# Attention and feed-forward kernel: full-size products of a pair placed first, maximum products spread two to a beat

**Profiler page.** One profiled execution on the slowest core, in us unless ns is written; L12 is line 12 of the kernel. 1 busy time (PEld: TensorE's weight loads), 2 busy tenths in 40 slices (PEclk: granted clock), 3 DMA queues, 4 the chain that ended last, 5 costly groups with the idle time before them and its releaser, 6 DMA issues.

```text
span 1503.6 us, 27153 instructions
## 1 busy us (share of the span) xinstructions
PE 1436.5 (96%) x9481; PEld 554.2 (37%) x9481; DVE 911.2 (61%) x1511; ACT 743.0 (49%) x847; POOL 1142.5 (76%) x567
## 2 busy tenths in 40 slices
PE   4799999999999999999999999999999999998686
PEld 2233333333333333333333333333333333333354
DVE  5655555665665555665665555666665555665674
ACT  3355544545545554455555555455555554445354
POOL 5388788778877778778887778778787778778373
PEclk8799999999999999999999999999999999999899
DMA  4000000010000000010000000010000000001001
GB/s 138 6 8 22 22 23 17 6 36 21 21 21 21 21 21 21 1 35 22 21 21 21 21 21 21 1 34 21 21 21 21 21 21 21 10 7 33 0 22 36
DMA packets 43215, 34.14 MB, mean 23 GB/s; under 512 B 20784, under 2 KB 38320, under 8 KB 43184
## 3 DMA queue, kind: packets, MB, share of 16 engines
q1 hardware_dynamic: 41376, 31.39, 8.3%
q10 hardware_dynamic: 1808, 2.36, 0.5%
HBM read 22.81 MB, written 2.35 MB: 17 GB/s over the span
## 4 chain that ended last, share of the span: by engine, by line
PE 90%; DVE 4%; POOL 2%; ACT 2%; issue 2%; DMA 1%; ACTq 0%; SPq 0%; POOLq 0%; DVEq 0%
PE ps L814 31%; PE ps L796 22%; PE ps L776 11%; PE ps L801 7%; PE ps L730 6%; PE ps L833 4%; PE ps L825 4%; PE ps L737 3%; DVE tile_max L1019 1%; ACT x_split L655 1%; PE ps L942 1%; POOL rstd L502 1%; DMA x_tok<-in_L_attn_x_dram 1%; POOL x_split L515 0%; POOL x_split L518 0%
## 5 line engine op out<-in xcount | busy, mean ns | idle before, releaser
L481 POOL TENSOR_TENSOR prob_sum<-prob_sum,probs 128x1024 f32<-128x1024 f32 (+1 forms) x384 | 918.7, 2392 | 245.2 <-ACT probs L593 222.8
L593 ACT ACTIVATE probs<-ps 128x1024 f32<-128x1024 f32 x512 | 517.1, 1024 | 530.6 <-PE ps L801 527.2
L1019 DVE TENSOR_REDUCE tile_max<-ps 128x1 f32<-128x512 f32 x1024 | 630.6, 682 | 183.4 <-PE ps L776 182.0
L814 PE MATMUL ps<-probs,v_slot 128*64 128x512 f32 x2048 | 495.5, 605 | 1.0 <-ACT o_raw L600 1.0
L776 PE MATMUL ps<-k_hi,q_hi 64*128 64x512 f16 x1024 | 202.4, 392 | 16.1 <-DVE tile_max L1019 14.6
L814 PEld LDWEIGHTS ps<-probs,v_slot 128*64 128x64 f32 x2048 | 127.5, 136 | 229.6 <-issue 200.8
L1007 DVE SCALAR_TENSOR_TENSOR q_lo<-ps,q_hi 128x1024 f16<-128x1024 f32 x32 | 39.2, 1224 | 277.8 <-ACT q_hi L560 277.8
L796 PE MATMUL ps<-q_hi,k_hi 64*128 64x512 f16 x1024 | 195.2, 378 | 4.3 <-DVE y_tok L1049 4.0
L801 PE MATMUL ps<-m_tile,ones 64*128 64x512 f16 x1024 | 194.5, 376 | 1.2 <-DMA m_tile<-max_rows 1.2
L796 PE MATMUL ps<-q_lo,k_hi 64*128 64x512 f16 x1024 | 194.5, 376 | 0.0
L796 PE MATMUL ps<-q_hi,k_lo 64*128 64x512 f16 x1024 | 194.5, 376 | 0.0
(11 more groups left out here) (91 smaller groups left out, 827.9 us busy)
## 6 DMA issues: line engine op xcount, KB each, us to landing
row_inv<-inv_dram SPq DMA_DIRECT2D x62, 256.0 KB, 3.9
w_slot<-w_split SPq DMA_DIRECT2D x31, 192.0 KB, 4.0
x_tok<-in_L_attn_x_dram SPq DMA_DIRECT2D x4, 512.0 KB, 13.6
x_slot<-x_split SPq DMA_DIRECT2D x4, 512.0 KB, 2.9
wp_slot<-in_L_attn_w_proj_dram SPq DMA_DIRECT2D x32, 64.0 KB, 3.6
out_dram<-x_split SPq DMA_DIRECT2D x8, 256.0 KB, 2.3
m_tile<-max_rows SPq DMA_DIRECT2D x64, 2.0 KB
sum_t<-row_sum SPq DMA_DIRECT2D x62, 4.0 KB, 2.0
```

Source lines behind the costliest of these rows:

```text
L481: pool.tensor_tensor(tot, a, probs[:, kt, heads, :], ALU.add).then_inc(summed, 1)
L593: act.activation(probs[:, step % KT, :, :], ring_of(f"S{step}").rearrange("p (h n) -> p h n", h=2), ACT.Exp).then_inc(exped, 1)
L814: mm = pe.matmul(o_ps[ROWS[h], :], v_slot[p.parity][:, kt, ROWS[h]], probs[:, kt, h, :], start=kt == 0, stop=kt == KT - 1)
L1019: dve.tensor_reduce(tile_max[:, h * KT + m // 2, m % 2:m % 2 + 1], side_bank[(2 * m + h) % 3], AX_X, ALU.max).then_inc(row_max, 1)
```

**Timings so far.**

- median of 3 runs: 1511.39 us (1508.43 to 1512.63)
- the profiled execution: 1505.46 us, span 1503.6 us
- PE (TensorE) busy: 1436.5 us, 96% of the span
- POOL (GpSimd) busy: 1142.5 us, 76%
- DVE (VectorE) busy: 911.2 us, 61%
- ACT (ScalarE) busy: 743.0 us, 49%
- exponential of a step, ACT L593: x512, 1024 ns each
- reduce of half a maximum couple, DVE L1019: x1024, 682 ns each
- low half of k or q, DVE L1007: x32, 1224 ns each
- adding y, DVE L1049: x31, 1224 ns each
- chain that ended last: PE 90%, DVE 4%, the rest 2% or less each
- granted clock, slices 2 to 38: 9 tenths or more of full speed

**Reference program.**

```python
q, k, v = (split_heads(x @ w) for w in (w_q, w_k, w_v))      # (4, 16, 1024, 64)
attn = softmax(einsum('bnqd,bnkd->bnqk', q, k) * 64 ** -0.5)
o = einsum('bnqk,bnkd->bnqd', attn, v)                      # heads joined again: (4, 1024, 1024)
y = layernorm(o @ w_proj + b_proj + x, eps=1e-6) * ln_gamma + ln_beta
x = layernorm(x + y)
h = silu(x @ wg.T) * (x @ wu.T)                             # wg, wu, wd: integers / 127
x = layernorm(x + h @ wd.T)
```

**Change tried.** In a pair, TensorE now makes the k, q and v projections of the next pair and the output projection of the pair two behind in one block, ahead of the first score step; they stood in beats 0, 1 and 5. The 16 maximum couples stand in all 8 beats: one in beat 0, three in beat 4, two in each of the others, one of them ahead of the first score step and one behind the second. The last two probability steps of a pair are weighed at its own end, behind steps 12 and 13 and the turning of the maxima, where before they were weighed in beat 0 of the next pair. The spread of the row sums moves from beat 4 to beat 3. VectorE adds y ahead of the first maximum, and inverts and normalises one pair behind rather than two; the last pair's order of work is changed to fit.

```diff
@@ -214,11 +214,11 @@
         out_free = [sem(f"out_free{s}") for s in range(2)]
         LAST = PAIRS - 1
 
-        MAX_AT = {1: (0, 1, 2), 2: (0, 1, 2), 3: (0, 1, 2), 4: (0, 1, 2), 5: (0, 1), 6: (0, 1)}
+        MAX_AT = {0: (0,), 1: (0, 2), 2: (0, 2), 3: (0, 2), 4: (0, 1, 2), 5: (0, 2), 6: (0, 2), 7: (0, 2)}
         assert sum(len(at) for at in MAX_AT.values()) == MAXJ
-        K_AT, V_AT, SPREAD_AT, O_AT, TURN_AT = 0, 1, 4, 5, 6
-        RING_USERS = ["S0", "S1", "K", "S2", "S3", "V", "S4", "S5", "S6", "S7", "S8", "S9", "SPREAD", "S10", "S11",
-                      "O", "S12", "S13", "S14", "S15"]
+        SPREAD_AT = 3
+        RING_USERS = ["K", "V", "O", "S0", "S1", "S2", "S3", "S4", "S5", "S6", "S7", "SPREAD", "S8", "S9", "S10", "S11",
+                      "S12", "S13", "S14", "S15"]
 
         def ring_of(user):
             return ring_ps[RING_USERS.index(user) % 2]
@@ -404,8 +404,6 @@
             place_max(0)
             for p in range(PAIRS):
                 n = p + 1
-                if p >= 2:
-                    spread_inverse(p - 2)
                 if n + 1 <= LAST:
                     sp.wait_ge(v_proj, n)
                     fetch_w(n + 1)
@@ -419,9 +417,9 @@
                     sp.dma_start(x_slot[:, :, :], x_split[:, (n + 1) // PB, :, :]).then_inc(x_here, 16)
                 if p >= 1:
                     fetch_sums(p - 1)
+                    spread_inverse(p - 1)
                 if n <= LAST:
                     place_max(n)
-            spread_inverse(LAST - 1)
             fetch_wp(LAST)
 
 
@@ -552,15 +550,15 @@
                 act.wait_ge(x_turned, b + 1)
                 act.activation(x_split[:, b, 0, :], x_ps[b], ACT.Copy).then_inc(x_high, 1)
 
-            def keep_q(n, first=False):
+            def keep_q(n):
 
                 act.wait_ge(q_proj, n.times(1, 1))
+                act.activation(q_hi[n.parity][:, :], side, ACT.Copy, scale=Q_SCALE).then_inc(q_high, 1)
+
+            def keep_k(n, src, first=False):
+                act.wait_ge(k_proj, n.times(1, 1))
                 if not first:
                     act.wait_ge(scores, n.times(STEPS, -STEPS))
-                act.activation(q_hi[n.parity][:, :], side, ACT.Copy, scale=Q_SCALE).then_inc(q_high, 1)
-
-            def keep_k(n, src):
-                act.wait_ge(k_proj, n.times(1, 1))
                 act.activation(k_hi[n.parity][:, :], src, ACT.Copy, scale=1 / W_SCALE).then_inc(k_high, 1)
 
             def keep_v(n, src, first=False):
@@ -610,9 +608,9 @@
             split_x(0)
             split_w(1)
             split_w(2)
-            keep_q(start, True)
+            keep_q(start)
             split_x(1)
-            keep_k(start, side)
+            keep_k(start, side, True)
             keep_v(start, side, True)
             split_x(2)
             split_x(3)
@@ -628,24 +626,22 @@
             def pair(p, behind, last):
                 n, q = p.step(1), p.step(-1)
                 first = behind == 0
+                if not last:
+                    keep_k(n, ring_of("K"), first)
+                    keep_q(n)
+                    keep_v(n, ring_of("V"), first)
                 for beat in range(KT):
-                    if beat == 7 and not last:
-                        keep_max_rows(n)
                     exp(p, 2 * beat, first, last)
                     if beat == 5:
                         keep_o(p, 0, behind < 2)
                     exp(p, 2 * beat + 1, first, last)
-                    if beat == 0 and not last:
-                        keep_q(n, first)
-                        keep_k(n, ring_of("K"))
-                    if beat == 0 and behind:
-                        keep_o(q, 1, False)
-                    if beat == 1 and not last:
-                        keep_v(n, ring_of("V"), first)
-                    if beat == 4 and behind:
+                    if beat == SPREAD_AT and behind:
                         keep_sum(q, ring_of("SPREAD"), behind == 1)
                     if beat == 5 and last:
                         first_norm(Pair(act, 0, 0))
+                if not last:
+                    keep_max_rows(n)
+                keep_o(p, 1, False)
 
             def apply(g, k, dst, src, done):
 
@@ -694,7 +690,6 @@
             end = Pair(act, LAST // 2, LAST % 2)
             turn_kept(Pair(act, 0, 0))
             first_norm(Pair(act, 0, 1))
-            keep_o(end, 1, False)
             act.wait_ge(summed_late, 2 * ADDS)
             act.wait_ge(summed, 2 * ADDS * PAIRS)
             keep_sum(end, side, False)
@@ -757,8 +752,6 @@
                     pe.wait_ge(exped, p.times(STEPS, int(before[1:]) + 1))
 
             def project_q(n):
-                pe.wait_ge(w_here[n.parity], n.second(16, 16))
-                pe.wait_ge(x_here, n.batch(16, 16))
                 pe.wait_ge(row_max, n.times(2 * MAXJ))
                 project(w_slot[n.parity], x_slot, 0, side, q_proj)
 
@@ -872,46 +865,40 @@
             def pair(p, behind, last):
                 n, q, r = p.step(1), p.step(-1), p.step(-2)
                 absent = (("K", "V") if last else ()) + (() if behind else ("SPREAD",)) + (() if behind == 2 else ("O",))
+                if not last:
+                    pe.wait_ge(w_here[n.parity], n.second(16, 16))
+                    pe.wait_ge(x_here, n.batch(16, 16))
+                    ring_free(p, "K", absent)
+                    project(w_slot[n.parity], x_slot, 1, ring_of("K"), k_proj)
+                    project_q(n)
+                    ring_free(p, "V", absent)
+                    project_values(w_slot[n.parity], x_slot, ring_of("V"))
+                if behind == 2:
+                    ring_free(p, "O", absent)
+                    project_o(r, ring_of("O"))
                 m = 0
                 for beat in range(KT):
                     for gap in range(3):
-                        if gap < 2 and gap in MAX_AT.get(beat, ()) and not last:
+                        if gap in MAX_AT[beat] and not last:
                             max_tiles(n, m)
                             m += 1
                         if gap < 2:
                             score(p, 2 * beat + gap, absent)
-                        elif gap in MAX_AT.get(beat, ()) and not last:
-                            max_tiles(n, m)
-                            m += 1
-                    if beat == K_AT and not last:
-                        project_q(n)
-                        ring_free(p, "K", absent)
-                        project(w_slot[n.parity], x_slot, 1, ring_of("K"), k_proj)
-                    if beat == V_AT and not last:
-                        ring_free(p, "V", absent)
-                        project_values(w_slot[n.parity], x_slot, ring_of("V"))
-                    if beat == O_AT and behind == 2:
-                        ring_free(p, "O", absent)
-                        project_o(r, ring_of("O"))
-                    if beat == 7 and last:
-                        project_o(q, side)
                     if beat == SPREAD_AT and behind:
                         ring_free(p, "SPREAD", absent)
                         spread_sum(q, ring_of("SPREAD"))
-                    if beat == 0:
-                        if behind:
-                            weigh(q, STEPS - 2)
-                            weigh(q, STEPS - 1)
-                    else:
+                    if beat:
                         weigh(p, 2 * beat - 2, behind == 0)
                         weigh(p, 2 * beat - 1, behind == 0)
-                    if beat == TURN_AT and not last:
-                        turn_max(n)
+                if not last:
+                    turn_max(n)
+                weigh(p, STEPS - 2)
+                weigh(p, STEPS - 1)
+                if last:
+                    project_o(q, side)
 
             over_pairs(pe, pair, lambda p: pair(p, 2, True))
             end = Pair(pe, LAST // 2, LAST % 2)
-            weigh(end, STEPS - 2)
-            weigh(end, STEPS - 1)
 
             def project_end(half):
 
@@ -1066,22 +1053,23 @@
             def pair(p, behind, last):
                 n, q, r = p.step(1), p.step(-1), p.step(-2)
 
+                part_k(n, ring_of("K"))
                 part_q(n)
-                part_k(n, ring_of("K"))
+                if behind == 2:
+                    add_y(r, ring_of("O"))
                 for m in range(MAXJ):
                     max_tiles(n, m)
-                    if m == 2 and behind == 2:
-                        norm_o(r)
-                    if m == 13 and behind == 2:
-                        add_y(r, ring_of("O"))
+                    if m == 9 and behind:
+                        invert(q, behind == 1)
+                    if m == 13 and behind:
+                        norm_o(q, behind == 1)
                 join_max(n)
-                if behind:
-                    invert(q, behind == 1)
 
             def last_pair(p):
 
                 q, r = p.step(-1), p.step(-2)
                 g0, g1 = Pair(dve, 0, 0), Pair(dve, 0, 1)
```

(11 more changed lines are left out.)

**Effect.** Change in run time: +1.2%.

The changed kernel takes 1527.71 us (median of 4 runs, 1527.65 to 1530.17) against 1511.09 us in the runs beside it; the ratio is 1.0125 with a 95% interval of 1.0113 to 1.0137. It is slower by 16.6 us. The span of its profiled execution is 1525.9 us, 22.3 us more than the 1503.6 us of before; the larger difference comes from the kernel before, whose profiled execution was the shortest of all its runs.

What follows compares the result with a forecast made beforehand. TensorE was taken to set the pace: net 0.8 us a pair times 30 adds 24 us, the ends take off 6.5, so 1511.4 us becomes 1529, marked down to 1524 us; 8 in 10 between 1502 and 1537.

Steps and rivals of the forecast that it cites:

- maximum 15: Late in a pair: normalising o (2.05 us) stands behind maximum 13, so this maximum waits for its bank, 0.35 us.
- TensorE sets the pace: In the loop TensorE never stands idle, a pair takes 42.18 us; work unchanged, only changeovers and new waits count.
- Fewer changeovers: Around the maxima, a weighing block's entry and exit, and the four gathered full-size blocks: 0.2 us a pair saved.
- Three waits of 1.0 us together: In each pair TensorE newly waits for adding y, an exponential and a maximum's bank: 0.35, 0.3 and 0.35 us.
- the adding of y at score step 1: The second score step takes the output projection's buffer and waits until y is added: 0.35 us with the weight load.
- the exponential at score step 3: Step 3 waits for the exponential of step 1, 1.02 us long, with no weighing between: 0.3 us.
- No other waits: In the loop the prediction counted three added waits of TensorE and no more.
- Net 0.8 us a pair: In the loop, waits of 1.0 us less 0.2 us saved; times 30 pairs it is 24 us.
- The end of the last pair: The weighing goes first, so the last pair no longer idles 5.03 us for o_norm ahead of its projection: minus 5 us.
- the start: At the kernel's start the front block covers the fetch of the first maxima: minus 1.5 us.
- The strongest way to the other side: VectorE and ScalarE hand over quickly, three waits vanish, 0.2 us a pair and the end are gained: 1499 us; faster 0.22.
- The range and the mark-down: Sum 1529 us, lowered to 1524 us since each wait may prove shorter; 8 in 10 between 1502 and 1537 us.

**Why the prediction was right, and where only its sum was.**

The prediction was 1524 us, with slower the likeliest side; the kernel took 1527.7 us. The mechanism was right in its main line (new waits outweigh what is saved), but three of its terms were not, and that the sum came out near is luck. The main cause of the slowdown is new waits of TensorE in every pair of heads, 2.34 us together, against 1.4 us saved: a pair grew from 42.14 to 43.12 us, 27.3 us over 28 pairs. The two largest waits, for ScalarE's copy of o and at the last of the 16 maximum couples (maximum 15), make up 1.3 us; with both taken out, by moving one ScalarE copy and one VectorE multiplication in their queues, the kernel took 1489.9 us, 1.3% below the kernel before.

Point by point:

- *TensorE sets the pace and the work stays the same, so only changeovers and waits count.* Right, but for one thing: the profile of the kernel before lists no wait of TensorE in the loop, yet ten times a pair a maximum started 0.1 us late because VectorE had not freed its PSUM bank. The prediction took this for a changeover.
- *Fewer changeovers (a product behind one of another kind, 0.1 us) save 0.2 us a pair.* The worst term: 1.4 us were saved. The step that failed was to take the 0.31 us of a maximum behind a score step for the price of changing products. It is mostly the price of a weight load (0.10 us) that can't run ahead because VectorE frees the bank too late; with two couples to a beat it is free in time (0.21 us), and 0.8 us a pair go. Putting the maxima back to three a beat brought 0.76 us of it back at those places (0.20 to 0.96 us a pair); the time grew by only 10.3 us, since a wait of the spread (the product that spreads the row sums) went away with it. Gathering the full-size products gave another 0.5 us.
- *Three waits of 1.0 us together.* All three are there: the adding of y at score step 1 with 0.48 us (predicted 0.35), the exponential at score step 3 with 0.27 (0.3), maximum 15 with 0.62 (0.35). The last was sized with 2.05 us for VectorE's normalising of o; it took 2.46 us, for it waits for the addition that GpSimd is in.
- *No other waits* (the prediction counts three). Wrong by two. The weighing of step 8 waits 0.67 us for ScalarE's copy of the first half of o, which stands behind the exponential of step 10. Before, the output projection (2.0 us) stood ahead of that weighing and covered the copy; the prediction followed what the moved block would wait for and not what it had been hiding. The spread, one beat earlier than before, waits 0.3 us.
- *Net 0.8 us a pair.* It was 0.98: the saving was put 1.2 us too small, the waits 1.3 us. The sum came out because two errors of like size cancelled.
- *The end of the last pair gives 5 us, since its projection no longer waits for o_norm, and the start gives 1.5 us.* The start gave 3.1 us. The last pair gave 3.6 us, of which 1.7 us were lost again behind it: the 5 us of idle time ahead of that projection didn't go, they are 6.05 us now, for the normalising came later too (7.7 us behind the last score step in place of 4.2).
- *The strongest way to the other side, that the three waits come to nothing, 1499 us.* It didn't happen by itself. With only two of the five waits removed the kernel took 1489.9 us, so 1499 us was even too high for it, as the saving was reckoned too small.
- *The range and the mark-down.* The working gave 1529 us, and 5 us were taken off for waits that might prove shorter. The waits proved longer, so 1527.7 us lies nearer the unmarked sum; 16.6 us of loss were measured against 12.6 forecast.

Which wait counts can't be read off their lengths. Taking out the one for the copy of o alone gained nothing (1528.65 us); taking out the one at maximum 15 alone gained 15.4 us (1512.3 us); with that one out, the first was worth 22.4 us. As long as the normalising stood ahead of the last maxima, the stretch from maximum 10 to maximum 15 was set by the chain over the exponential of step 10, GpSimd's additions, the normalising and VectorE's reduces (11.51 us with the wait for the copy taken out, 11.52 us with it), and TensorE's wait for the copy lay beside it.

**What to carry to other kernels.**

When a block of products is moved, list what other engines did while it ran, at the old place as well as the new: at the old place this one hid a copy of 0.6 us, at the new one the splitting of q, and taking it from either opened a wait. When two waits stand in one stretch, remove both before judging either; beside the wait that the profile shows there may run a longer chain. The distance between two fixed marks, compared across kernels, shows that chain. A short multiplication in a queue that others depend on belongs where nobody waits behind it, above all when its duration depends on another engine.

**What the runs showed of the hardware.**

Normalising o is a VectorE product of two float32 tensors in SBUF, and it doesn't overlap with an addition of GpSimd, which reads SBUF too: it waits for the end of the running one, and the next one waits for it. In four kernels it ended 1.08 or 1.09 us after the addition that was running when it was issued, whenever it was issued: it took 2.46 us in the changed kernel, 3.14 us with the copy of o moved, 2.92 or 2.80 us behind the last maximum, and 2.05 or 1.97 us in the kernel before, where the addition ran from 690.13 to 692.50 and it ended at 693.58. Each time the addition behind it took 3.21 or 3.22 us in place of 2.35, and ended 2.21 us after the normalising. With the copy moved and the normalising behind the last maximum it was issued between two additions in every other pair and 0.09 us before an addition's end in the rest, and took 1.22 us in both; timeline of that kernel, a pair of the second kind:

```profile
668.99 2.36 POOL L479 TENSOR_TENSOR prob_sum<-prob_sum,probs 128x1024 f32<-128x1024 f32 x1
671.43 3.26 POOL L479 TENSOR_TENSOR prob_sum<-prob_sum,probs 128x1024 f32<-128x1024 f32 x1
...
671.26 1.22 DVE L1031 TENSOR_TENSOR o_norm<-o_raw,row_inv 128x1024 f32<-128x1024 f32 x1
```

The maximum reduces and the adding of y, which read PSUM and at most one tensor of SBUF, kept their 0.68 and 1.22 us under the same additions. The Trainium skill, "SBUF — State Buffer", section "Who interferes with whom", states that a VectorE instruction with two SBUF inputs contends with a GpSimd one that reads SBUF, that the shared port pair is an exclusive lock, and that a VectorE instruction with at most one SBUF input (outside the two-port modes) doesn't contend. The traces agree: 1.08 us behind the addition's end in the first case, 0.68 and 1.22 us unchanged in the last.

A weight load of a maximum ran ahead of its own matmul where VectorE had freed the bank by then, and not where it hadn't: 0.21 us from start to start in the first case, 0.30 to 0.32 us in the second, for weights that take 0.10 us to load. The Trainium skill, "TensorE: Matmul & The Clock Gate", section "Step-by-step: what each phase is for", says that TensorE pulls weight loads ahead of matmuls in flight. The traces agree where VectorE is ready; that a bank freed late keeps the load back is shown by the traces of this case.
